# Vision tower on eight cores: residual through output projection 1 by GpSimd, score passes 1 in four uses of four PSUM banks, transposes, zeros by ScalarE, a new order

### What is the reference?

```python
# per image: x (12, 224, 224) -> h (197, 192)
pooled = x.reshape(12, 14, 16, 14, 16).sum(axis=(2, 4))
h = concat([cls_tok, einsum('cij,ce->ije', pooled, channel_weights)])   # 197 tokens
h = h + attn(layernorm(h), w_attn, b_attn, w_proj, b_proj)              # 12 heads of 16, causal
h = h + ffn(layernorm(h), Wg, bg, Wqkv, bqkv, Wproj, bproj, A, ba, Bm, bb)
# attn: softmax(q k^T * 192**-0.5, causal) v, then w_proj
# ffn:  softmax router over 8 experts, top 2; low-rank update of q, k, v (rank 16);
#       softmax(q k^T * 16**-0.5) v over 12 heads, then Wproj
```

### What does the change do?

- `out1` no longer multiplies `pt` by `h0_w`. Unused rows 18 to 31 of strip 0 of `pt` now carry a second copy of the pooled rows; GpSimd takes them out (`low_rows`) and adds them to the first third of the heads (`residual`), and `w_values` gets `h0_w` in those rows when it is folded.
- `spread` and `mt1` are transposes; the sign of the maxima moves into `shifted1`.
- The raw pass 1 has two uses of four banks instead of three, with the last third's second query tile cut into 128 and 69 keys; the shifted pass 1 has two instead of three. `max1_3` joins the two partial maxima.
- The zeros of the stack's lower rows are written by ScalarE (`max_ones2`), not by VectorE (`stack_pads`).
- All start times and bank assignments are new; at the start `load_wa`, which waits for the clears, is now the first load.

```diff
@@ PLAN, SLOTS: start order of all steps and their banks are given anew; some of the lines @@
-    "load0": (43, 329, 1798, 3052, 5409, 6120, 7257, 7959),
+    "load0": (243, 372, 2105, 3543, 5500, 6196, 7737, 7983),
-    "load1": (0, 1366, 2154, 4304, 5015, 7146, 7540, 8826),
+    "load1": (119, 1519, 2461, 4412, 5106, 6977, 7867, 8795),
-    "pooled": (1862, 4084, 5894, 6525, 7937, 8704, 10119, 10622),
+    "pooled": (2236, 4454, 5759, 6664, 7973, 8462, 9787, 10671),
-    "mx1_0": (3580, 6348, 8540, 10375, 13402, 15805, 18816, 22971),
+    "mx1_0": (4099, 7014, 8159, 10857, 13751, 15556, 18489, 22468),
-    "mx1_1": (3130, 6033, 9906, 11221, 14631, 16544, 20581, 23355),
+    "mx1_1": (3841, 6406, 9479, 11855, 14261, 16208, 19977, 22923),
-    "mx1_2": (3887, 6146, 9302, 11638, 15307, 16925, 18162, 22232),
-    "st1_1": (4482, 7233, 10961, 12804, 17263, 18615, 22428, 24637),
+    "st1_1": (5413, 8841, 11326, 13282, 17467, 19792, 21917, 24028),
-    "st1_2": (4759, 7652, 10859, 12584, 17161, 18702, 21201, 24838),
+    "residual": (7454, 10359, 13234, 15071, 19268, 21196, 23636, 26700),
-    "out1": (6850, 9568, 12978, 14959, 19131, 20200, 24264, 26625),
+    "out1": (7516, 10473, 13467, 15169, 19594, 21258, 24213, 26762),
+    "low_rows": (2561, 4667, 7516, 10421, 13501, 15133, 19330, 21258),
-    "load_cen": (86,),
+    "load_cen": (162,),
-    "load_wa": (167,),
+    "load_wa": (0,),
-    "centre": (1135,),
+    "centre": (1084,),
-    "stack_pads": (0,),
...
     if _s[:2] == "mx":
-        READERS[_s] = ["max" + _s[2:]]
+        READERS[_s] = ["max1_1", "max1_2"] if _s == "mx1_1" else ["max" + _s[2:]]
     if _s[:2] == "st":
-        READERS[_s] = ["probs" + _s[2:]]
+        READERS[_s] = ["probs1_1", "probs1_2"] if _s == "st1_1" else ["probs" + _s[2:]]
...
-        minus_ident = sb("minus_ident", [128, 128])
         row_val = sb("row_val", [2, T], BF16)
+        low_rows = sb("low_rows", [RG, 1])
+        low_sel = sb("low_sel", [NQ, 128])
+        low = [sb(f"low{k}", [RG, T]) for k in range(2)]
...
+                    again = chan_sel[:, :, RL:RL + NQ]
+                    make(pool.memset(again, 1.0))
+                    make(pool.memset(low_rows[:], 1.0))
+                    make(pool.memset(low_sel[:], 0.0))
+                    select(again, ALU.is_ge, 0.0, 0, [[XP, XT], [-2 * NP, NQ]], 1)
+                    select(again, ALU.is_ge, 0.0, 2 * NP - 1, [[-XP, XT], [2 * NP, NQ]], -1)
+                    select(row_sel[:, RL:RL + NQ], ALU.not_equal, 1.0, C, [[-1, NQ]], 1)
+                    select(low_rows[:], ALU.is_ge, 0.0, -RL, [[0, 1]], 1)
+                    select(low_rows[:], ALU.is_ge, 0.0, RL + NQ - 1, [[0, 1]], -1)
+                    select(low_sel[:], ALU.not_equal, 1.0, RL, [[-1, 128]], 1)
...
+                elif step == "low_rows":
+
+                    pool.wait_ge(act_done, at(i, "pooled_rows"))
+                    pool.wait_ge(pool_done, at(i, before=("residual",), depth=2))
+                    pool.tensor_scalar(low[i % 2][:], pt[i % PT_DEPTH][0:RG, 0:T], low_rows[:, 0:1], None, ALU.mult).then_inc(pool_done, 1)
+                elif step == "residual":
+
+                    pool.wait_ge(dve_done, at(i, "heads1"))
+                    pool.wait_ge(pool_done, at(i, "low_rows"))
+                    pool.tensor_tensor(o_t[0][i % 2][0:RG, 0, 0:T], o_t[0][i % 2][0:RG, 0, 0:T], low[i % 2][:], ALU.add).then_inc(pool_done, 1)
...
-            def raw_groups(i, step, tile, thirds):
-
-                (q0, q1), nk, pitch = ((0, T0), T0, T0) if tile == 0 else ((T0, T), T, SL)
-                rows, n = q1 - q0, len(thirds)
-                banks_of = by_group(step, i, rows)
-
+            def raw_groups(i, step, tile):
+
+                banks_of = by_group(step, i)
+                units = ([(T0 * t, t, 0, 0, T0) for t in range(HT)] + [(HT * T0, HT - 1, T0, 0, T0)] if tile == 0 else
+                         [(0, HT - 1, T0, T0, T)] + [(T1 + T * t, t, T0, 0, T) for t in range(HT - 1)])
+                pitch = T0 if tile == 0 else T
+
+                for x, (col, t, q0, k0, k1) in enumerate(units):
+                    for j in range(HG):
+                        pe.matmul(banks_of[:, j, col:col + k1 - k0], ptn[i % 2][RG * j:RG * j + RG, q0:q0 + T0],
+                                  keys[i % 2][RG * j:RG * j + RG, t, k0:k1], start=(x == 0), stop=False)
+                for j in range(HG):
+                    n, w = (HT, T0) if tile == 0 else (2, T1)
+                    late = banks_of[:, j, 0:pitch * n].rearrange("p (t k) -> p t k", t=n)[:, :, 0:w]
+                    ins = pe.matmul(late, ident_b[:, :], causal[:, 0:w].unsqueeze(1).broadcast_to([T0, n, w]), start=False, stop=(tile == 0))
+                    if tile == 1:
+                        ins = pe.matmul(banks_of[:, j, 2 * T:2 * T + T1], ident_b[:, :], causal[:, 0:T1], start=False, stop=True)
+                ins.then_inc(pe_done, 1)
+
+            def masked_groups(i, step, tile, n, base=0, last=True):
+
+                w, pitch = (T0, SL) if tile == 0 else (T1, T1)
+                for j in range(HG):
+                    early = by_group(step, i, w)[:, j, base:base + pitch * n].rearrange("p (t q) -> p t q", t=n)[:, :, 0:w]
+                    ins = pe.matmul(early, ident_b[0:w, 0:w], causal_t[0:w, 0:w].unsqueeze(1).broadcast_to([w, n, w]),
+                                    start=False, stop=last)
+                if last:
+                    ins.then_inc(pe_done, 1)
+
+            def shifted_groups(i, step, tile, thirds, base=0, mask=True, last=True):
+
+                (k0, k1), pitch = ((0, T0), SL) if tile == 0 else ((T0, T), T1)
                 for x, t in enumerate(thirds):
                     for j in range(HG):
-                        pe.matmul(banks_of[:, j, pitch * x:pitch * x + nk], ptn[i % 2][RG * j:RG * j + RG, q0:q1],
-                                  keys[i % 2][RG * j:RG * j + RG, t, 0:nk], start=(x == 0), stop=False)
-                for j in range(HG):
-                    late = banks_of[:, j, 0:pitch * n].rearrange("p (t k) -> p t k", t=n)[:, :, q0:nk]
-                    ins = pe.matmul(late, ident_b[0:rows, 0:rows], causal[0:rows, 0:rows].unsqueeze(1).broadcast_to([rows, n, rows]),
-                                    start=False, stop=True)
-                ins.then_inc(pe_done, 1)
-
-            def shifted_groups(i, step, tile, thirds):
-
-                (k0, k1), pitch = ((0, T0), SL) if tile == 0 else ((T0, T), T1)
-                banks_of = by_group(step, i, k1 - k0)
-                for x, t in enumerate(thirds):
-                    for j in range(HG):
-                        rows = slice(RG * j, RG * j + RG)
-                        pe.matmul(banks_of[:, j, pitch * x:pitch * x + T - k0], keys[i % 2][rows, t, k0:k1], ptm[i % 2][rows, k0:T],
-                                  start=(x == 0), stop=False)
-                w, n = k1 - k0, len(thirds)
-                for j in range(HG):
-                    early = banks_of[:, j, 0:pitch * n].rearrange("p (t q) -> p t q", t=n)[:, :, 0:w]
-                    ins = pe.matmul(early, ident_b[0:w, 0:w], causal_t[0:w, 0:w].unsqueeze(1).broadcast_to([w, n, w]),
-                                    start=False, stop=True)
-                ins.then_inc(pe_done, 1)
+                        rows, col = slice(RG * j, RG * j + RG), base + pitch * x
+                        pe.matmul(by_group(step, i, k1 - k0)[:, j, col:col + T - k0], keys[i % 2][rows, t, k0:k1], ptm[i % 2][rows, k0:T],
+                                  start=(col == 0), stop=False)
+                if mask:
+                    masked_groups(i, step, tile, len(thirds), base, last)
...
-                        ins = pe.matmul(place(step, i)[:, SL * t:SL * t + D], qv_side[:, 1, t, :], wp1[:, t, :], start=True, stop=True)
+                        ins = pe.matmul(place(step, i)[:, SL * t:SL * t + D], qv_side[:, 1, t, :], wp1[:, t, :], start=True, stop=(t > 0))
+                        if t == 0:
+                            pe.matmul(place(step, i)[:, 0:D], low_sel[:], h0_w[0:NQ, :], start=False, stop=True)
...
-                        ins = pe.matmul(place("mt1", i)[:, a:b], max_cols[0:b - a, t].rearrange("p j c -> p (j c)"), minus_ident[0:b - a, 0:b - a],
-                                        start=True, stop=True)
+                        ins = pe.transpose(place("mt1", i)[:, a:b], max_cols[0:b - a, t].rearrange("p j c -> p (j c)"), ident[0:b - a, 0:b - a])
...
-                    shifted_groups(i, "st1_1", 0, (2,))
-                elif step == "st1_2":
-
-                    claim(i, "st1_2", after=("shifted1",))
-                    shifted_groups(i, "st1_2", 1, (0, 1, 2))
+                    shifted_groups(i, "st1_1", 0, (2,), mask=False)
+                    shifted_groups(i, "st1_1", 1, (0, 1, 2), base=SL, last=False)
...
-                        ins = pe.matmul(place("spread", i)[:, a:b], rstd_tok[0:b - a, t].rearrange("p j c -> p (j c)"), ident[0:b - a, 0:b - a],
```

(204 more changed lines are left out.)

21 lines of the change are left out of this document (4 added, 17 removed), and 227 rows, old and new, of tables (PLAN, SLOTS, STEPS).

### What does the profiler show before the change?

One profiled execution on the slowest core, in us unless ns is written; L12 is line 12 of the kernel. 1 busy time (PEld: TensorE's weight loads), 2 busy tenths in 40 slices (PEclk: granted clock), 3 DMA queues, 4 the chain that ended last, 5 costly groups with the idle time before them and its releaser, 6 DMA issues.

```text
span 361.7 us, 7773 instructions; the slowest of 8 cores (348.8 to 361.7 us)
## 1 busy us (share of the span) xinstructions
PE 301.8 (83%) x3022; PEld 240.5 (66%) x3022; DVE 236.7 (65%) x475; ACT 173.3 (48%) x290; POOL 80.8 (22%) x120
## 2 busy tenths in 40 slices
PE   0059999789899999898999999888899898879744
PEld 0016766557787866776787679677788877668634
DVE  4880285558578667779857568667885788384521
ACT  2534323222323234548645841865846765855740
POOL 7320127763934920210001000201001101010000
PEclk9999999999657999999999999999999999998895
DMA  7999334952953660160007101704100806471000
GB/s 178 223 208 277 95 89 112 277 149 81 294 159 91 161 81 2 42 114 2 0 3 139 33 2 34 132 6 120 35 19 19 151 4 103 83 120 33 2 17 17
DMA packets 18167, 33.49 MB, mean 93 GB/s; under 512 B 2751, under 2 KB 15252, under 8 KB 18132
## 3 DMA queue, kind: packets, MB, share of 16 engines
q1 hardware_dynamic: 18132, 33.01, 39.5%
HBM read 28.15 MB, written 4.84 MB: 91 GB/s over the span
## 4 chain that ended last, share of the span: by engine, by line
PE 65%; DVE 14%; ACT 12%; issue 6%; POOL 2%; DVEq 0%; POOLq 0%; ACTq 0%
PE banks L1169 7%; PE banks L869 6%; PE banks L1013 6%; PE banks L833 4%; PE banks L1045 4%; ACT stack L1181 3%; PE banks L872 3%; PE banks L821 3%; PE banks L837 3%; PE banks L1054 3%; PE banks L1094 3%; PE banks L927 3%; PE banks L808 2%; PE banks L848 2%; DVE stack L1458 2%
## 5 line engine op out<-in xcount | busy, mean ns | idle before, releaser
L1436 DVE TENSOR_REDUCE part<-xs 112x14 f32<-112x896 f32 (+1 forms) x24 | 31.2, 1308 | 2.8 <-POOL xs L734 2.2
L808 PE MATMUL banks<-stack 128*69 128x197 bf16 (+1 forms) x192 | 24.0, 263 | 6.1 <-ACT stack L1181 3.1
L869 PE MATMUL banks<-p,va 128*32 128x197 f32 x384 | 27.3, 359 | 1.5 <-ACT p L1372 0.9
L1013 PE MATMUL banks<-wp,o_t 128*128 128x192 f32 x96 | 20.9, 376 | 6.2 <-issue 5.6
L771 POOL TENSOR_TENSOR rstd<-rstd,minus_half 128x2 f32<-128x2 f32 x8 | 5.5, 693 | 91.3 <-DVE rstd L1599 91.2
L729 POOL TENSOR_TENSOR pieces<-rest,pieces 128x591 bf16<-128x591 f32 x8 | 10.7, 1334 | 65.4 <-ACT pieces L1181 65.4
L1181 ACT ACTIVATE taken<-banks 128x591 f32<-128x591 f32 x16 | 10.6, 661 | 29.9 <-PE banks L872 29.8
L833 PE MATMUL banks<-keys,ptn 32*69 32x197 f32 (+1 forms) x384 | 23.2, 357 | 1.8 <-issue 1.2
L808 PEld LDWEIGHTS banks<-stack 128*69 128x69 bf16 (+1 forms) x192 | 17.4, 112 | 10.7 <-ACT stack L1181 4.4
L821 PE MATMUL banks<-stack 96*69 96x197 bf16 (+1 forms) x192 | 21.9, 250 | 2.0 <-ACT p L1303 0.8
L1013 PEld LDWEIGHTS banks<-wp,o_t 128*128 128x128 f32 x96 | 18.8, 224 | 7.1 <-issue 6.2
(11 more groups left out here) (231 smaller groups left out, 770.4 us busy)
## 6 DMA issues: line engine op xcount, KB each, us to landing
xs<-in_x_dram SPq DMA_DIRECT2D x24, 784.0 KB, 7.2
stack<-kept SPq DMA_DIRECT2D x64, 73.9 KB, 3.9
kept<-pieces SPq DMA_DIRECT2D x24, 147.8 KB, 2.4
stack<-kept SPq DMA_DIRECT2D x16, 147.8 KB, 3.9
out_dram<-y SPq DMA_DIRECT2D x8, 96.0 KB
p<-in_L_ffn_Wqkv_dram SPq DMA_DIRECT2D x1, 432.0 KB
out_dram<-y SPq DMA_DIRECT2D x8, 51.8 KB
p<-in_L_attn_w_attn_dram SPq DMA_DIRECT2D x1, 288.0 KB
```

What stands on the lines that cost most here:

```text
L808: ins = pe.matmul(place(step, i)[0:k1 - k0, SL * x:SL * x + T], key(i, h, 128)[:, k0:k1], query(i, h, 128)[:, queries:T], start=True, stop ...
L869: pe.matmul(place(step, i)[32 * j:32 * j + 32, SL * t:SL * t + T], va[n][:, 0, n * (4 * t + j), :], p0[n][:, 4 * t + j, :], start=True, st ...
L1013: ins = pe.matmul(place("out2", i)[:, SL * tt:SL * tt + D], o_t[1][i % 2][:, t, 128 * tt:128 * tt + 128], wp2[:, t, :], start=(t == 0), st ...
L1436: return dve.tensor_reduce(part[i % 2][:, t, :], x_buffer(i, t)[:, 0:rows * IMG].rearrange("p (r j w) -> p j r w", r=rows, w=P), AX.XY, AL ...
```

### What were the times without the change?

| | before |
|---|---|
| median of 3 runs | 364.21 us (360.16 to 367.19) |
| profiled execution | 363.46 us; span of its slowest core 361.7 us |
| busy: PE, PEld, DVE, ACT, POOL | 83%, 66%, 65%, 48%, 22% |
| chain that ended last | PE 65%, DVE 14%, ACT 12%, issue 6%, POOL 2% |
| granted clock, mean per core | 0.924 to 0.966 of full speed |

### What happened to the run time?

New time over old: 0.9704, so faster.

The kernel after takes 351.42 us (351.18 to 351.59), beside 364.9 us of the kernel before: ratio 0.9704, interval 0.9615 to 0.9794. By these medians that is 13.5 us less; in three later sessions the median of the kernel before was 363.3 us, which makes it 11.9.

A forecast was written before the change was run, and what follows sets the result against it. It took the kernel to be bound by a chain that is 65% TensorE. 364.2 - 8 (TensorE) - 3 (start) + 1.5 (GpSimd) was given as about 354, with fewer bank claims 353 us; 344 to 363 in 8 of 10 cases.

The forecast's parts named there:

- TensorE work, forecast 8 us: Residual product and doubled transposes leave TensorE, score products are added: net 13 us less, at 65% 8 us off the end.
- the chain's share of 65%: TensorE's part of the chain over the whole span, taken as the share of saved TensorE time that comes off the end.
- The transposes of the deviation and of the maxima: Two TensorE matrix products become one-pass transposes: 3.0 and 2.2 us less in 128-row halves, some 2.8 in both 69-row halves.
- The extra score products, forecast 3.2 us: One more unit of four 128-column score matmuls per image on TensorE, 64 records, adding 3.2 us.
- The start, forecast 3 us earlier: Two VectorE memsets of 4.0 us leave the chain before the first pooling; first scores expected 3 us earlier.
- The weights were centred: At the start, cen was expected to be turned 3 to 4 us earlier.
- VectorE, forecast even: On VectorE one reduction grows and the third shrinks by as much, so its time stays even.
- The larger reduction: VectorE's reduction over twelve groups grows to sixteen, from 1.76 to about 2.34 us.
- GpSimd, forecast 1.5 us in all: Two small GpSimd operations per image, one of about 0.6 us before output projection 1; charged 1 to 2 us in all.
- Fewer bank claims may add a little: Fewer claims of banks might gain slightly more, taking the forecast from about 354 to 353 us.

### Why was the prediction right, though its sum was not?

**Main cause.** The kernel is 12 to 13.5 us faster by the medians (351.4 us for 363.3 to 364.9), and 10.7 by the ratio, because its plan, the start order and bank numbers of all steps, was made anew together with four bank uses for score passes 1; neither half gained alone as it was tried. With the new plan and the four uses, but the TensorE work put back, the kernel took 354.0 us, 9.3 less than the 363.3 of before. The four uses alone in the old plan took 373.1 us, 9.8 more than before. Six uses in the new plan took 383.6 us, 32.2 more than after. The places of the merged uses in the one and of the two added uses in the other were picked by a simple rule (the later of two places; right behind a neighbour) and not by a new plan, so these two show that the halves of this kernel belong together, and not that no other plan could do with six. The TensorE work taken out adds 2.6 us (351.4 for 354.0; the runs of the two, 351.18 to 351.59 and 350.63 to 355.49, touch), and the moved zeros nothing (351.5 with them put back). The forecast was 353 us, and the time 351.4: right in total, but by luck, as the largest term of the sum was mis-caused and the main cause had no price in it. (364.2 - 8 - 3 + 1.5 is 354.7, too, and not about 354.)

**TensorE work, forecast 8 us.** The forecast took 13 us less busy time by the chain's share of 65%. This is the step that failed. In the old plan, taking out just the residual product and the doubled transposes gave 2.3 us (361.0 for 363.3), for 6.1 us less of TensorE's busy time (283.6 for 289.7, medians over the cores). Putting the same work back in the new plan cost 2.6 us, for 5.6 us of busy time (283.7 for 278.1). So both factors were too large. The slowest core alone, 283.4 for 301.8 us, would make it 18 us and mislead, since the cores of the kernel before were busy 280.1 to 301.8 us with the same matmuls. TensorE's share of the chain fell from 65% to 41%, while "issue", time in which an engine waits for nothing that the profile shows, rose from 6% to 19% and GpSimd from 2% to 13%. The share says who is working along the chain in that execution, and not how much of a saving passes to the end. On single rows of the slowest core the sizes were nearer. The transposes of the deviation and of the maxima cost 5.3 us for 8.4 in their 128-row parts and 4.1 for 6.4 in their 69-row parts, so 5.4 us less in all and not 8.0. The extra score products, forecast 3.2 us, cost less: 23.8 us for 23.2, and the raw pass's causal masks 16.4 for 14.9, 2.1 more together.

**The start, forecast 3 us earlier.** The weights were centred 2.7 us earlier (19.0 for 21.7 us, median), near the 3 to 4 forecast, but the first scaled rows (`ptn`, from which the scores are made) came 3.8 us later. The forecast named ScalarE as the engine that takes over the zeros and gave it no time: it writes four pieces of 2.15 us, from 15.06 to 23.4 us, in front of the copies of the fold. But this is not the whole of it. With x loaded first the centring came at 10.5 us and the scaled rows at 42.7, no gain; with the zeros back on VectorE the scaled rows came at 43.4. In the old plan the same move of the zeros brought them from 38.7 to 33.4 us, and all of these 5.3 us reached the end. What is left is the order, which no run tests by itself: the new plan puts the fold of the values and some transposes of weights ahead of the variance that the scaled rows need. In the kernel with the TensorE work put back, which also leaves out the residual's constants and its product in the fold, 2.6 of the 3.8 us went away.

**VectorE, forecast even.** The larger reduction took 2.29 us (forecast 2.34) and the small one 0.43 for 0.97. The new `max1_3`, which joins two partial maxima of 4 elements per row and was left out of the sum, took 4.4 us in eight, but only because two of the eight took 1.30 and 2.03 us; the median is 0.16 us (last section). All steps for the maxima together are 40.5 us for 36.2, 4.3 more.

**GpSimd, forecast 1.5 us in all.** Its step between heads and projection took 0.59 us (forecast 0.6). It is part of the difference of 2.6 us, and was not measured by itself.

**"Fewer bank claims may add a little".** This was the place for the main cause. With nothing else changed, fewer claims cost 9.8 us in the old plan, at the places they were given there. What gains is the plan that was built on them.

**What stays open.** How the new plan gains is seen only in part. Between the scaled rows of image 0 and those of image 2 it needs 38.4 us for 53.5 before. In the profile 45 to 90 us, before on its slowest core and then after on its slowest (TensorE, weight loads, VectorE, ScalarE, GpSimd, mean granted clock, DMA share, GB/s), GpSimd and the DMA get through more of x:

```profile
45.00:90.00 45.00, 40.52 (x329) 28.55 (x328) 29.80 (x36) 11.38 (x25) 25.66 (x21) 0.96 0.52 139
```

```profile
45.00:90.00 45.00, 38.23 (x335) 29.11 (x337) 33.68 (x45) 9.12 (x16) 37.07 (x31) 0.73 0.76 213
```

It is so on all cores: GpSimd is busy 36.1 to 38.9 us of this stretch for 25.7 to 33.9, at 196 to 233 GB/s for 139 to 178. But this lead does not make the gain by itself. The kernel with six uses in the new plan, 32 us slower, has it too: the same 38.4 us between the scaled rows, GpSimd 35.6 to 37.9 us, 191 to 215 GB/s. It loses 17 us before the first result. What the four uses save there has not been taken apart.

A part of the gain of the slowest core is that the cores lie closer: 343.4 to 349.6 us, for 348.8 to 361.7. The slowest core gained 12.1 us and the mean of the eight 9.0, so it is about a quarter. This is not a better clock, whose mean over the cores is 0.941 (0.949 before). It may be which work meets the low level (next section), but no run isolates that, and spreads of 4.2 us (only the TensorE work out) and 10.7 us (only the zeros moved) came with gains of 2.3 and 5.3 us.

### What carries over to other kernels?

Where each engine runs a fixed list, a plan and the buffers it was made for are one thing: judge a new use of buffers only with a plan made for it, and do not add up what its parts give alone. Here the parts gave 2.3, 5.3 and -9.8 us in the old plan; together they gave -11.9 us there, and about 12 us with a plan of their own. A busy engine's share of the chain is no factor for savings; look at what the next step on that engine would wait for once the work is gone, and compare busy times by the median of the cores. When work moves to another engine at the start, write down what stands behind it there, to the same detail as where it left.

### What did the runs show of the hardware?

**The clock falls at different places on different cores.** In the kernel before, in windows of 15 us (length, then busy us of TensorE, weight loads, VectorE, ScalarE and GpSimd, granted clock, DMA share, GB/s), core 1:

```profile
60.00:75.00 15.00, 10.58 (x129) 7.67 (x129) 9.69 (x11) 3.03 (x7) 12.75 (x10) 0.73 0.78 211
75.00:90.00 15.00, 12.47 (x117) 9.75 (x118) 12.46 (x25) 5.05 (x8) 8.88 (x11) 1.00 0.60 153
```

and core 3 of the same execution:

```profile
75.00:90.00 15.00, 13.82 (x127) 9.75 (x127) 11.69 (x18) 2.61 (x6) 6.79 (x6) 0.89 0.30 88
90.00:105.00 15.00, 13.69 (x109) 11.01 (x111) 9.64 (x26) 4.46 (x8) 12.23 (x11) 0.61 0.90 256
105.00:120.00 15.00, 14.57 (x103) 11.67 (x96) 11.63 (x19) 4.55 (x9) 6.44 (x6) 0.71 0.43 121
```

Core 1 is at the lower of the two levels (1.2 GHz) for half of a window in which TensorE is busy 71% of the time; core 3 between 90 and 120 us, where it is busy 91 and 97%. Core 1 ended at 348.8 us and core 3 at 361.7. The Trainium skill, "TensorE: Matmul & The Clock Gate", the section "HAM oscillation — how this bites in real kernels", puts such falls down to idle stretches while waiting for DMA. In this trace there was idle time near the falls looked at, but it did not end with a DMA transfer. On core 1 TensorE waited 1.00 us for VectorE, ran from 56.4 to 58.6 us, fell to the low level in the window from 58 us on, and waited 4.7 us more for VectorE. On core 3 it waited 1.31 us for VectorE until 91.7 us, and the clock fell between 92 and 94. But a wait of 1.08 us for ScalarE until 85.8 us, in front of the same products on core 1, was followed by full clock until 120 us. So these windows do not tell which wait brings a fall.

**A small VectorE operation sometimes ended only when a large one of GpSimd did.** `max1_3`, 69x4 elements, has a mean of 550 ns on the slowest core of the kernel after, but a median of 160:

```profile
L1503 DVE TENSOR_TENSOR max_cols<-max_cols x8: 153/160/2031, 55.7 to 245.0; 69x4 f32<-69x4 f32 x8
```

On every core two of the eight were long, 1.2 to 1.5 us and 2.0 us, and each of these sixteen ended within 0.1 us of an addition of x on GpSimd that had begun before it (start, length, what):

```profile
108.80 4.12 POOL L734 TENSOR_TENSOR xs<-xs 112x896 f32<-112x896 f32 x1
110.92 2.03 DVE L1503 TENSOR_TENSOR max_cols<-max_cols 69x4 f32<-69x4 f32 x1
```

Of the two, the addition of GpSimd was long itself here (4.12 us, for a median of 2.08 of its line). No run changes one of the two engines alone, so what holds them up is not shown.
